# Token convolution as a matmul of shifted rows; first token norm and Gram matrix beside the last chunk; pooled scan in halves

### Which function is being tuned?

```python
# L0, for each image (96 channels, 64 x 64): four-direction selective scan in windows
def step(h, inp):
    u_l, d_l, B_l, C_l = inp
    dA = jnp.exp(d_l[..., None] * A)
    h = h * dA + (d_l * u_l)[..., None] * B_l[:, :, None, :]
    y = jnp.einsum('bkdn,bkn->bkd', h, C_l)
    return (h, y)
y = _ln(y, outnorm_g, outnorm_b) * jax.nn.silu(z)
# after it the gated y goes through out_proj_w, and the sum with the block's input is the image
# L1: depthwise 25 x 25 kernel that has 8 taps in each of 4 channels and none in the other 92,
# times the input, plus bias, plus the input
# L2, L3: tokens = image.  a layer norm, linear attention (a Gram matrix of the normed tokens,
# small 96 x 96 products, one matmul per tile), a layer norm, a feed-forward in fp8, with residuals
```

### What does the change do?

The four convolution channels are loaded as 36 rows, each a channel shifted by one tap, and one matmul per tile with a 36 x 96 weight replaces the taps on VectorE. Tiles 0 to 2 of the convolution and the first token norm are placed beside the last chunk's steps, tiles 3 to 7 in a hand-ordered tail between and behind the parts of the last chunk's output norm, whose gain and bias are folded into the projection weights. The Gram matrix is summed in that tail. The tokens' memory and PSUM banks are shared by both blocks. In a pooled step the third tile's scan is issued as two scans of 256 elements, one before and one behind the scan of the first two tiles. The means of the output norm read both halves of `y_b` straight, which removes a copy and a matmul in each chunk. The diff is cut to its core:

```diff
-STRIPS = 32
-RS = H // STRIPS
-CR = RS + 2 * PAD
 HR = H + 2 * PAD
 FIELD = len(CONV_CH) * HR * CW
 
-CONV_GROUPS = ((0, STRIPS, False, True), (STRIPS, 2 * STRIPS, True, False), (2 * STRIPS, 4 * STRIPS, True, True))
-CONV_STEPS = len(CONV_GROUPS) * len(TAPS) + 3
+WINDOWS = 9
+CONV_GROUPS = ((False, True), (True, False), (True, True), (True, True))
...
+BESIDE, EARLY = 3, 5
+LAST_OF = {
+    "tensor": {
+        ("bias", 0): (5,), ("post", 0): (9, 11), ("post", 1): (13,), ("post", 2): (19,),
+        ("centre", 0): (21,), ("centre", 1): (25,), ("centre", 2): (29,),
+        ("conv", 0): (17,), ("conv", 1): (21,), ("conv", 2): (25,), ("var", 0): (22,), ("var", 1): (26,), ("var", 2): (30,),
+    },
+    "scalar": {
+        ("bias", 0): (5,), ("post", 0): (9, 11), ("post", 1): (14, 15), ("post", 2): (20,),
+        ("centre", 0): (21,), ("centre", 1): (25,), ("centre", 2): (29,),
+        ("conv", 0): (17,), ("conv", 1): (21,), ("conv", 2): (25,), ("var", 0): (22,), ("var", 1): (26,), ("var", 2): (30,),
+    },
+    "vector": {("post", 1): (14,)},
+    "gpsimd": {
+        ("post", 1): (16, 16), ("conv", 0): (18,), ("conv", 1): (22,), ("conv", 2): (26,),
+        ("var", 0): (23,), ("var", 1): (27,), ("var", 2): (31,),
+    },
+    "sync": {("windows", 0): (5,), ("ones", 0): (18,), ("late", 1): (22,), ("windows", 1): (23,), ("ones", 1): (26,), ("consts", 0): (27,)},
...
+    def xa(self, j):
+
+        return (self.slot(2, j) if j < BESIDE else self.slot(0, j - BESIDE))[0:C + 1]
...
+        def window(j):
+            rows = slice(0, len(CONV_CH) * WINDOWS)
+            if j < BESIDE:
+                return xs[rows, old, j, :]
+            return shared.slot(2, j)[rows] if j < EARLY else shared.slot(1, j - EARLY)[rows]
...
+            def load_windows(n):
+
+                first, end = ((0, BESIDE), (BESIDE, EARLY), (EARLY, J))[n]
+                sp.wait_ge(stored, 16 * STORES * (last - 1 + n if n else last - 1))
+                if n == 0:
+                    sp.wait_ge(y_added, at(last, NS, 0))
+                    sp.dma_start(w_conv, d["w_conv"]).then_inc(taps_in, 16)
+                else:
+                    step_done(sp, at(last, NS, NS if n == 2 else 2 * NPAIRS))
+                for g, (by_rows, by_cols) in enumerate(CONV_GROUPS):
+                    start = g * HR * CW + (first * PS + (0 if by_rows else PAD)) * CW + (0 if by_cols else PAD)
+                    rows = (end - first) * PS
+                    if n == 0:
+                        dst = xs_old[g * WINDOWS:(g + 1) * WINDOWS, :]
+                    else:
+                        dst = shared.slots(2 if n == 1 else 1, BESIDE if n == 1 else 0, end - first)[g * WINDOWS:(g + 1) * WINDOWS, :]
+                    sp.dma_start(dst.rearrange("p (r w) -> p r w", w=W),
+                                 bass.AP(d["field"].tensor, start, [[3 * (CW * by_rows + by_cols), WINDOWS], [CW, rows], [1, W]])
+                                 ).then_inc(windows_in, 16)
...
+            def side(n, what):
+
+                if what == "conv":
+                    take_bank(tap_act, n + 1)
+                    pe.wait_ge(taps_in, 16)
+                    pe.wait_ge(windows_in, 16 * len(CONV_GROUPS))
+                    pe.matmul(work[0:C, :], w_conv, window(n), start=True, stop=True).then_inc(tap_full, 1)
+                elif what == "centre":
+                    take_bank(side_act, at(n, SIDE_ACT, 2))
+                    pe.wait_ge(tap_pool, n + 1)
+                    pe.matmul(work[0:C, :], centre_c[:, :], image[:, n * T:(n + 1) * T], start=True, stop=True).then_inc(side_full, 1)
+                else:
+                    take_bank(side_act, at(n, SIDE_ACT, 3))
+                    pe.wait_ge(side_act, at(n, SIDE_ACT, 1))
+                    pe.matmul(work[0:C, :], mean_c[:, 0:1].broadcast_to([C, C]), sq[:, :], start=True, stop=True).then_inc(side_full, 1)
...
+            def tail():
+
+                turns, early_var = drive[:, 0, :], drive[:, 0, :]
+                pe.wait_ge(scanned, at(last, NS, POOLED[-1] + 1))
+                pe.wait_ge(post_loaded, 16 * chunks)
+                pe.wait_ge(scaled_w, 4)
+                pe.wait_ge(prep_act, at(last, PA, act_silu(3)))
+                sums = rows_of(second[0:C, :])
+                pe.matmul(second[0:C, :], ident[0:C, 0:C], image[:, last * T:(last + 1) * T], start=True, stop=False)
+                pe.matmul(sums, ident_alpha[:, :], windows_of(hact[:, :]), start=False, stop=False)
+                add(last, NS - 3)
+                pe.matmul(sums, w_bias[:, 0, :], windows_of(gate[:, last % 2, 0, :]), start=False, stop=False)
+                pe.matmul(sums, w_bias[0:DB, 1, :], windows_of(gate[0:DB, last % 2, 1, :]), start=False, stop=False)
+                add(last, NS - 2)
+                step_done(pe, at(last, NS, NS))
+                conv(3, drive[:, 2, :])
+                turn(0, turns)
+                centre(3, drive[:, 1, :])
+                add(last, NS - 1)
+                gram(0)
+
+                take_bank(last_dve, V_A)
+                pe.wait_ge(last_act, Y_B)
+                pe.wait_ge(last_dve, Y_A)
+                means_a(work).then_inc(last_pe, 1)
+                means_b(y_b).then_inc(last_pe, 1)
+                pe.wait_ge(last_act, SQ_A)
+                variance_a(y_a)
+                pe.wait_ge(last_act, SQ_B)
+                variance_b(y_a).then_inc(last_pe, 1)
+
+                var(3, early_var)
+                pe.wait_ge(blended, 1)
+                conv(4, drive[:, 2, :])
+                pe.wait_ge(last_dve, ROOTED_A)
+                pe.matmul(sums, w_gain[:, 0, :], windows_of(y[:, 0, :]), start=False, stop=False)
+                pe.wait_ge(last_dve, ROOTED_B)
+                pe.matmul(sums, w_gain[0:DB, 1, :], windows_of(y[0:DB, 1, :]), start=False, stop=True).then_inc(last_pe, 1)
+                centre(4, work)
+                pe.wait_ge(logged, 1)
+                turn(1, turns)
+                gram(1)
+                turn(2, turns)
+                gram(2)
+                var(4, early_var)
+                pe.wait_ge(logged, 2)
+                turn(3, turns)
+                gram(3)
+                turn(4, turns)
+                gram(4)
+
+                conv(5, drive[:, 2, :])
+                conv(6, drive[:, 1, :])
+                conv(7, y_a)
+                centre(5, y_b)
+                pe.wait_ge(last_act, LAST_OUT)
+                centre(6, second)
+                var(5, drive[:, 0, :])
+                centre(7, work)
+                var(6, drive[:, 2, :])
+                turn(5, y_a)
+                gram(5)
+                var(7, drive[:, 1, :])
+                turn(6, y_a)
+                gram(6)
+                turn(7, y_a)
+                gram(7)
...
-                    scan_of(hs[:, slot, 2, :], decay_c[:, :], drive_c[:, pooled_no(c, s) % 2, :], scanned)
+                    scan_of(hs[:, slot, 2, half(0)], decay_c[:, half(0)], drive_c[:, pooled_no(c, s) % 2, half(0)], half_scanned)
                     dve.wait_ge(driven, at(c, NS, s + 1))
                 else:
                     dve.wait_ge(driven_ab, driven_no(c, s) + 1)
                 scan_of(flat(hs[:, slot, 0:2, :]), flat(decay[:, k // 2, s % RING, 0:2, :]), flat(drive[:, 0:2, :]), scanned_ab)
-                if not pooled:
+                if pooled:
+                    scan_of(hs[:, slot, 2, half(1)], decay_c[:, half(1)], drive_c[:, pooled_no(c, s) % 2, half(1)], scanned)
...
+            def blend_tile(j, bank):
+
+                dve.wait_ge(conv_done, j - BESIDE + 1)
+                if j == BESIDE:
+                    dve.wait_ge(stored, 16 * STORES * (chunks - 1))
+                here = image[:, j * T:(j + 1) * T]
+                dve.scalar_tensor_tensor(here, bank[0:C, :], ones[:, 0:1], here, ALU.add, ALU.mult).then_inc(blended, 1)
+
+            def norm(j, bank):
+
+                dve.wait_ge(rooted, j - BESIDE + 1)
+                dve.scalar_tensor_tensor(xa(j)[0:C, :], bank[0:C, :], bias_c[:, 0:1], tile_rs[j - BESIDE], ALU.add, ALU.mult).then_inc(normed, 1)
+
...
+            def tail():
+
+                step_done(dve, at(last, NS, NS))
+                blend_tile(3, drive[:, 2, :])
+                dve.wait_ge(driven_pool, len(POOLED) * chunks)
+                copy_turned(0, drive[:, 0, :])
+                dve.wait_ge(y_added, at(last, NS, NS))
+                dve.wait_ge(post_full, at(last - 1, OUT, OUT))
+                dve.tensor_copy(y[:, 0, :], y_a[:, :]).then_inc(last_dve, 1)
+                dve.wait_ge(last_act, SQ_A)
+                dve.tensor_tensor(v_a[:, :], work[:, :], gate[:, last % 2, 0, :], ALU.mult).then_inc(last_dve, 1)
+                dve.wait_ge(last_act, SQ_B)
+                dve.tensor_tensor(v_b[0:DB, :], y_b[0:DB, :], gate[0:DB, last % 2, 1, :], ALU.mult).then_inc(last_dve, 1)
+                dve.wait_ge(last_act, LAST_ROOT)
+                dve.wait_ge(last_dve, V_B)
```

(143 more changed lines are left out.)

381 lines of the change are left out of this document (227 added, 154 removed).

### Where does the old version spend its time?

The page is one execution under the profiler, slowest core; times in us unless marked ns, Lnnn a source line. Parts: engine busy times, 40 slices in busy tenths (PEclk is TensorE's granted clock), DMA queues, the critical chain, the costliest instruction groups (busy, mean ns, idle before and its releaser), DMA issues. The chain is left out here.

```text
span 1507.0 us, 14215 instructions; the slowest of 8 cores (1501.9 to 1507.1 us)
## 1 busy us (share of the span) xinstructions
PE 1219.8 (81%) x4078; PEld 368.1 (24%) x4078; DVE 1308.0 (87%) x1063; ACT 947.2 (63%) x1338; POOL 1249.5 (83%) x554
## 2 busy tenths in 40 slices
PE   3699998888887898888888888878887887745986
PEld 1222222222221222222222222222222222212342
DVE  2279999999999999999999999999999999713464
ACT  3477677667666756675678566857785554214574
POOL 3189899999998999899999999999989999612252
PEclk9779999989999989999999999999999899856998
DMA  6456667765666656665666665656645565110000
GB/s 168 103 113 146 134 128 141 142 138 127 135 150 137 132 120 142 141 140 119 147 138 135 125 145 135 138 121 133 150 123 138 131 154 113 40 35 25 1 1 21
DMA packets 93259, 177.15 MB, mean 118 GB/s; under 512 B 19737, under 2 KB 21117, under 8 KB 93054
## 3 DMA queue, kind: packets, MB, share of 16 engines
q1 hardware_dynamic: 93182, 176.26, 53.3%
HBM read 121.14 MB, written 4.65 MB: 83 GB/s over the span
## 5 line engine op out<-in xcount | busy, mean ns | idle before, releaser
L997 POOL TENSOR_TENSOR hs<-hs,c_all 128x1536 f32<-128x1536 f32 x256 | 879.3, 3441 | 97.7 <-DVE hs L921 89.2
L921 DVE TENSOR_TENSOR_SCAN hs<-decay,drive 128x1024 f32<-128x1024 f32 (+1 forms) x352 | 687.3, 1975 | 0.0
L736 ACT ACTIVATE decay<-dd,a_neg 128x504 f32<-128x504 f32 x608 | 395.7, 706 | 261.4 <-DVE hs L921 248.5
L914 DVE TENSOR_TENSOR drive<-dd,b_bank 128x1024 f32<-128x1024 f32 (+1 forms) x352 | 370.0, 1076 | 33.5 <-DMA dd<-stage 8.4
L555 PE MATMUL y_a<-hs,fold 128*64 128x512 f32 x1024 | 301.2, 657 | 15.2 <-POOL hs L997 13.8
L526 PE MATMUL y_a<-zeros 128*128 128x512 bf16 x912 | 244.4, 407 | 0.0
L1012 POOL TENSOR_TENSOR drive_c<-dd,b_all 128x512 f32<-128x512 f32 x160 | 203.2, 1270 | 4.5 <-issue 3.7
L921 DVE TENSOR_TENSOR_SCAN hs<-second,drive_c 128x512 f32<-128x512 f32 x160 | 194.4, 1215 | 1.2 <-POOL drive_c L1012 1.0
L736 ACT ACTIVATE second<-dd,a_neg 128x504 f32<-128x504 f32 x160 | 107.7, 673 | 59.8 <-DVE hs L921 59.6
L555 PE MATMUL y_b<-hs,fold 128*64 128x512 f32 x512 | 137.5, 617 | 0.0
L598 PE MATMUL work<-pad,w_tap 97*128 97x512 f32 x270 | 132.4, 620 | 4.9 <-POOL pad L1021 4.9
(11 more groups left out here) (202 smaller groups left out, 1131.6 us busy)
## 6 DMA issues: line engine op xcount, KB each, us to landing
c_all<-crow_scratch SPq DMA_DIRECT2D x512, 128.0 KB, 3.9
dd<-stage SPq DMA_DIRECT2D x192, 256.0 KB, 5.6
b_all<-crow_scratch SPq DMA_DIRECT2D x320, 128.0 KB, 4.1
ysq<-crow_scratch SPq DMA_DIRECT2D x42, 64.0 KB
crow_scratch<-proj SPq DMA_DIRECT2D x8, 256.0 KB, 2.1
image<-in_x SPq DMA_DIRECT2D x4, 384.0 KB, 7.1
act_scratch<-hs SPq DMA_DIRECT2D x1, 1536.0 KB, 8.1
hact<-act_scratch SPq DMA_DIRECT2D x8, 192.0 KB, 3.2
```

Of the source, the lines that this page charges most:

```text
L736: i = act.activation(dst[:, :, lo:hi], src[:, :, lo:hi], ACT.Exp, scale=a_neg[:, k, t, n:n + 1])
L914: dve.tensor_tensor(drive[:, tiles, :], dd[:, place_no(c, k) % PLACES, tiles, 1, :], b_bank[:, :].rearrange("p (o t) -> p o t", o=1).broad ...
L921: dve.tensor_tensor_scan(dst, dec, drv, 0.0, ALU.mult, ALU.add).then_inc(done, 1)
L997: pool.tensor_tensor(r, r, c_all[:, at(c, NS, s) % CRING, :].rearrange("p (o t) -> p o t", o=1).broadcast_to([128, TILES, T]), ALU.mult).t ...
```

### How long did it take before?

| | before |
|---|---|
| time, median of 3 runs | 1512.19 us (1510.74 to 1512.72) |
| profiled execution, its time | 1509.6 us |
| its span on core 2, the slowest by a hair | 1507.1 us |
| VectorE, GpSimd, TensorE, ScalarE busy | 87%, 83%, 81%, 63% |
| mean granted clock, share of full | 0.920 |
| ends of scan loop, first block, Gram matrix | 1308.9, about 1347.9, 1401.1 us |
| after the last scan: weighting on GpSimd | 3.42 us |
| there: two matmuls 128x512 fp32 | 1.97 to 2.07 us |
| there: one activation 128x512; one product 96x512 on VectorE | 0.59 to 0.69; 0.68 us |
| there: strips loaded, from issue to the first tap | 1348.29 to 1356.33 us |
| GpSimd in a pooled step: weighting 128x1536, third drive 128x512 | 3.44, 1.27 us |
| decay of the pooled tile, table load (ScalarE) | 673 ns, 1283 ns |

### Faster or slower?

Run time went down by 2.9%.

| | before | after |
|---|---|---|
| median of 4 runs | 1511.47 us | 1467.47 us (1466.96 to 1469.19) |
| ratio, 95% interval | | 0.9707 (0.9683 to 0.9731) |
| spans of the 8 cores, profiled run | 1501.9 to 1507.1 us | 1456.2 to 1465.2 us |
| end of the last scan, mean of the 8 cores | 1307.9 us | 1304.8 us |
| from there to the copy of the Gram matrix, mean | 91.4 us | 51.0 us |

So 40.4 of the 44 us come from the end, and the loop of 256 steps, where VectorE got a gain of its own, gave 3.1.

What follows compares the result with a forecast made beforehand. VectorE was taken to set the pace until the last scan, then a serial chain of small matmuls and activations at a low clock, 92 us. 1512 - 13 - 45 = 1454, plus 3 for stalls: 1457 us, range 1444 to 1473.

Steps and rivals of the forecast that it cites:

- The end: After the last scan: an estimated 47 us in place of 92, a gain of 45.
- Output norm and projection: After the last scan: from weighting to the final copy, 23 us remain, of which the means take 8.
- Storing the image and loading the last windows: After the last scan: store and window load take about 9 us.
- these tiles off the chain: After the last scan: token tiles 0 to 4 leave the serial chain, with no time counted for them.
- Tiles 5 to 7: After the last scan: these token tiles take about 12 us.
- the change of the block: After the last scan: the block change takes 3 us.
- The halves: Pooled steps: a half scan last covers a 0.19 us wait; about 0.1 us saved per step, 16 us over 160.
- stalls: Last chunk: 3 us added to the summed time.
- those 13 us: Loop: the part counted of 16 us saved over 160 pooled steps, since GpSimd's own work leaves no room to follow.
- the way to a slower kernel: Pooled steps: single decay buffer rewritten later, ScalarE 0.4 us late in most; 64 us lost, 1518 us; slower 0.03.
- The time left until its next reader: Pooled decay buffer: rewritable only after the second half, 1.75 us before its next reader instead of about 3.4.
- no room to follow: GpSimd: its work in a pooled step (3.44 and 1.27 us) blocks following; last chunk from 143 to about 151 us.

### Why was the prediction right and where it was not?

The forecast was 1457 us, with 1444 to 1473; 1467.5 us was measured. The main cause of the outcome was foreseen: the token convolution, the first token norm and the Gram matrix of tiles 0 to 4 no longer follow the last chunk one after another. From the last scan to the copy of the Gram matrix the kernel took 91.4 us on the mean core and takes 51.0, and with the halved scans undone and only the rearrangement left it ran at 0.976 of the time before (0.971 to 0.982), about 39 us less. Of the 10.5 us by which the forecast was too low, 4.6 lie in this end and 7 in the loop. That it is no more is in part luck, since some terms that were wrong cancelled each other.

**The end: the sum nearly right, its terms not.** The prediction put 47 us in place of 92, a gain of 45; 40.4 came.

- Output norm and projection had 23 us; they took 20.0 on the mean core, against 34.0 before. The prediction had priced the means at 8 us, with matmul pairs of 2 us. They took 3.8 (core 5), because the granted clock was 1.00 behind the last scan, where it had been 0.57. An estimate from the rows: eight matmul pairs on that path at 1.02 to 1.12 us in place of about 2 are some 7 to 8 of the 14 us gained there, and the rest is work taken off the path. No run separates the two. TensorE had stood idle there for the last weighting, 4.2 us, and now has work of the tokens and of the projection in that time; that this keeps the clock up is likely and was not tried.
- Storing the image and loading the last windows had 9 us. The last of their transfers is seen 6 us after the image is copied (1327.7 and 1333.8 us on core 5), and TensorE does not stand for them. What stands in their place are 11.0 us in which TensorE turns tiles 1 to 4 and multiplies them into the Gram matrix. The prediction had these tiles off the chain, at nothing; the two errors nearly cancel.
- Tiles 5 to 7 had 12 us, at the durations of a full clock, and the change of the block 3; together they took 20.0. This is the term that was mis-sized. Ahead of them TensorE turned and multiplied small blocks (0.50 and 0.93 us of work) with pauses of 0.65 us for VectorE's copies; then, on seven of the eight cores, the granted clock fell to 0.50, the lower of its two levels (1.2 GHz), and a matmul pair took 1.9 us instead of 1.0. With those pauses filled by empty matmuls the clock stayed at 1.00, this last part took 15.9 us, the end 45.8 and the kernel 1462.65 us. On the eighth core of the changed kernel the clock stayed at 1.00 with the pauses as they were, and its end took 46.1 us.

So about 5 us of the miss are the clock. The Trainium skill ("TensorE: Matmul & The Clock Gate", Part 1, *What's actually happening*) says that "the default state is throttled, and activity releases the throttle". The trace agrees in that the clock is 1.00 on all eight cores where the pauses are filled; behind the pauses as they were it is 0.50 on seven cores, and 1.00 on one.

**The halves: mechanism right, gain per step underestimated, and what it set off was missed.** The prediction read 0.19 us of waiting behind the long scan and took 0.08 for the further instruction, which gave 0.1 us per pooled step. Measured were 0.17 (4.64 to 4.47 us): a half takes 0.58 to 0.60 us of the engine, and the pair hardly more than the whole. That is 27 us over the loop and not 16. But the loop became only 3.1 us shorter, where 13, less 3 for stalls, had been counted. The failing step is that those 13 us were counted as if the other engines would follow. I had named the cause as the way to a slower kernel, priced it there at every step, and left it out of the likeliest case: the pooled decay stands in a single buffer, and with the halves its last reader comes 2.2 us later. The time left until its next reader was misread, too: 1.75 us in the prediction, 1.04 in the trace, from the end of a second half (647.71 us on core 5) to the start of the next first half (648.75), and the decay takes 0.69 of it. Even so it does not cost in every step, as my worst case had it, but where ScalarE then works without a pause: from step 24 to 27 of each chunk, 17 us with six table loads of 1.28 us. There VectorE stood 0.4 and 1.5 us (core 5, chunk 3), and steps 26 and 27 gave back 11.0 of the 15.5 us that steps 0 to 25 of six chunks had gained. VectorE's waits in these two steps were 8.6 us for ScalarE and 3.3 for GpSimd. In the kernel before with the halves alone they gave back the same 11.1 us, and that kernel gained 6.1 us in all. With the scan of step 23 whole again, and no other, the buffer came free earlier, and the two steps lost 2.5 us instead of 11.0.

On the table loads the Trainium skill ("ScalarE: Activation LUTs", *What ACT_TABLE_LOAD costs*) gives about 1283 ns, and a drain of about 1380 ns besides. The trace agrees with the first figure (1.28 us) and not with the second here: a load starts 0.01 us behind the decay before it, and the activation behind it starts 1.30 us after the load's start (648.45 and 649.75). By 2.66 us a load, ScalarE's run from step 24 to 27 would be 8 us longer than it is.

**Behind ScalarE stands GpSimd.** That GpSimd has no room to follow was in the prediction, but as a reason to take 3 us off. The runs show it as the second limit in the same steps. The halves brought VectorE's waits for GpSimd's third drive from 2.1 us per core (changed kernel with whole scans) to 6.3. With ScalarE's wait taken away by a whole scan in step 23 they grew to 9.7, steps 28 to 31 lost 4 us, and the kernel stayed at 1469 us. With the last chunk's step 14 whole as well, and 3.6 us of GpSimd's work per chunk cut, these waits went to 0.0, and the loop ended 12 us earlier, at 1290 us: 17.6 us before the loop of the kernel before. That is the part of the 27 us that comes through when both waits are gone; the work beside the last chunk (1.5 us) and the nine whole scans (about 1.5 us) are some of the rest.

**The last chunk.** The 3 us added for stalls were about right. The last chunk took 0.4 us more than in the kernel before, where the halves alone had saved 3.4; the work moved beside it cost 1.5 of that in the kernel with whole scans. 2.0 us of it are one wait at step 14, where ScalarE must write the pooled decay, after VectorE's second half, before it makes the root that VectorE waits for next; with that one scan whole the wait is gone. The kernel with that scan and those of step 23 whole took 1464.2 us, 5.3 less than with step 23 alone, which is more than the 2 us that this wait explains. A further 1.2 us at step 26 come from TensorE, whose row of B is late behind the side work (on core 2 the granted clock was 0.83 from 1270 to 1275 us and 0.50 from there to 1280); no run was made on that.

**What stays open**: how much of the 40 us at the end is the higher clock and how much the shorter path; what decides on a core whether the clock falls behind the pauses; and how much of the difference between the forecast's total and the measured one belongs to chance between cores. The spans of the eight cores differ by 9 us within one execution, and the time is that of the slowest.

### What carries over to other kernels?

When an instruction is split to cover a completion wait, ask which buffer its second half now holds longer, and follow the engine that refills it to the next stretch where it has no pause; the loss shows there, several steps on, and not where the split is. A loop in which a second engine is nearly as busy and a third has stretches without a pause pays out a gain on the first only as far as the others have room in the same steps, so price such a gain by the busiest stretch and not by the mean. And a chain of matmuls is to be priced twice, at either level of the clock: here the dense part of the end ran at 1.00 where the old one had 0.57, and the part behind small matmuls with pauses at 0.50 on seven of eight cores, until the pauses were filled.

### What did the runs show of the hardware?

- A scan of 128x256 takes 0.66 to 0.68 us and 0.58 to 0.60 of the engine from start to start, against 1.13 for 128x512: one more instruction costs 0.05 us here, a quarter of the 0.19 us that it hides.
- Empty matmuls made the kernel faster: 15 of them, of which three took 0.82 us together, took 5 us off the end.
- The same tail with the same pauses did not cost the same on every core, though nothing but the granted clock differed in the rows compared (1.00 on one, 0.50 on another): 6 of 40 cores, in the profiled executions of five kernels with this tail, took 45.4 to 46.1 us for the end, and the others 50.4 to 52.8.
